# The second stage of a fused vision tower rewritten: both halves of a turn routed in one set of wider steps

**Trace summary.** The page is one execution under the profiler, slowest core; times in us unless marked ns, Lnnn a source line. Parts: engine busy times, 40 slices in busy tenths (PEclk is TensorE's granted clock), DMA queues, the critical chain, the costliest instruction groups (busy, mean ns, idle before and its releaser), DMA issues. The chain is left out here.

```text
span 1045.3 us, 15596 instructions
## 1 busy us (share of the span) xinstructions
PE 743.4 (71%) x3791; PEld 488.6 (47%) x3792; DVE 514.1 (49%) x1357; ACT 315.6 (30%) x554; POOL 470.2 (45%) x467
## 2 busy tenths in 40 slices
PE   4799999999996677555775405777777187677760
PEld 3234433443443454343553405666666176566650
DVE  0254664574565488888888852232222133232220
ACT  0134343443443223212222102333333043333330
POOL 1021122022112034465444652777777637777774
PEclk9999999999998876677776756899888688988885
DMA  9976876695500921111111114554544143333320
GB/s 179 194 139 117 144 140 110 111 172 99 90 0 1 192 68 46 50 61 50 46 42 46 62 54 113 151 154 150 156 148 146 41 121 102 102 104 99 101 79 7
DMA packets 118113, 104.19 MB, mean 100 GB/s; under 512 B 27471, under 2 KB 111894, under 8 KB 118089
## 3 DMA queue, kind: packets, MB, share of 16 engines
q1 hardware_dynamic: 99400, 73.80, 34.4%
q0 software_dynamic: 17888, 29.93, 8.3%
q10 hardware_dynamic: 800, 0.16, 0.2%
HBM read 70.53 MB, written 35.43 MB: 101 GB/s over the span
## 5 line engine op out<-in xcount | busy, mean ns | idle before, releaser
L687 POOL DMA_INDIRECT routed_rows<-rows,bslot x128 | 129.6, 1013 | 156.4 <-DVE bids L902 85.1
L1159 POOL DMA_INDIRECT routed_rows<-cx x144 | 142.2, 988 | 62.1 <-issue 40.3
L1163 POOL DMA_INDIRECT out_dram<-cx x144 | 143.1, 994 | 59.5 <-issue 41.2
L451 PE MATMUL tok<-xb,M 128*64 128x512 f32 x512 | 131.1, 622 | 10.8 <-DMA xb<-in_x_dram 10.8
L1256 PE MATMUL ct<-cst,cx 128*128 128x128 f32 x288 | 50.0, 299 | 116.1 <-DMA cx<-routed_rows 116.1
L271 POOL TENSOR_TENSOR x<-keys,s 128x512 f32<-128x512 f32 x16 | 25.7, 1614 | 228.8 <-ACT q L331 228.8
L1209 DVE TENSOR_TENSOR chid<-cgl,ch 128x512 f32<-128x512 f32 x72 | 49.6, 688 | 159.7 <-ACT cgl L1181 159.7
L1231 PE MATMUL cyp<-w3s,chT 128*128 x576 | 96.2, 319 | 9.7 <-issue 5.8
L1201 DVE TENSOR_TENSOR cwy<-cyp,cx 128x256 f32<-128x256 f32 x72 | 30.6, 425 | 128.9 <-PE cyp L1231 128.7
L1248 PE MATMUL ch<-w12h,cxT 128*128 x288 | 91.5, 343 | 3.2 <-ACT cxT L1186 1.5
L1256 PEld LDWEIGHTS ct<-cst,cx 128*128 128x128 f32 x288 | 32.8, 148 | 128.5 <-DMA cx<-routed_rows 128.3
(11 more groups left out here) (192 smaller groups left out, 1308.3 us busy)
## 6 DMA issues: line engine op xcount, KB each, us to landing
cx<-routed_rows SPq DMA_DIRECT2D x288, 98.0 KB
xb<-in_x_dram SPq DMA_DIRECT2D x32, 576.0 KB, 9.7
xb<-in_x_dram SPq DMA_DIRECT2D x32, 512.0 KB, 7.9
routed_rows<-pad SPq DMA_DIRECT2D x2, 1666.0 KB, 16.2
routed_rows<-cx POOLq DMA_INDIRECT x144, 2.5
out_dram<-cx POOLq DMA_INDIRECT x144, 2.2
xb<-in_x_dram SPq DMA_DIRECT2D x32, 64.0 KB, 7.7
w<-in_L_ffn_w_dram SPq DMA_DIRECT2D x4, 512.0 KB, 9.8
```

Source lines behind the costliest of these rows:

```text
L451: last = pe.matmul(S[half][g * D:(g + 1) * D, :].rearrange("p (m v) -> p m v", v=V), M[:, hh, q, :], xb[:, half, g, hh:hh + 8, q * V:(q + ...
L687: pool.indirect_dma_start(out=xs[0], out_offset=bass.IndirectOffsetOnAxis(ap=slot[:, c, t:t + 1], axis=0), in_=rows[c][:, t, :], in_offset ...
L1159: pool.indirect_dma_start(out=xs[1], out_offset=bass.IndirectOffsetOnAxis(ap=xt[j][:, t, NEXT:NEXT + 1].bitcast(U32), axis=0), in_=xt[j][: ...
L1163: pool.indirect_dma_start(out=out_rows, out_offset=bass.IndirectOffsetOnAxis(ap=xt[j][:, t, ID:ID + 1].bitcast(U32), axis=0), in_=xt[j][:, ...
```

**Starting point.**

| what | value |
|---|---|
| time, median of 3 (lowest to highest) | 1045.14 us (1044.08 to 1047.03) |
| the profiled execution, its time / its span | 1047.1 us / 1045.3 us |
| busy over the span: TensorE, VectorE, GpSimd, ScalarE | 71%, 49%, 45%, 30% |
| mean granted clock of TensorE, as a share of full speed | 0.842 |

**Computes.**

```python
h = tok(x, W)                        # 16 x 1024 tokens of 64 features
# test-time layer: K, V, gates -> gradients of Ws, bs -> one AdamW step -> nWs, nbs
def _lmm(Ws, bs, x):
    for i in range(2):
        x = x + silu(x @ Ws[i] + bs[i])
    return x
h = h + _lmm(nWs, nbs, layernorm(h) @ Wq)
# mixture of 16 experts, the best two of each token
logits = layernorm(h) @ gate_w + gate_b
top_probs, top_idx = top_k(softmax(logits), 2)
h = h + sum over the two picks of p_e * ((silu(x2 @ w1[e]) * (x2 @ w2[e])) @ w3[e])
```

**Change tried.** In stage two VectorE treats the two halves of a turn together from the normalisation on: one inverse root, one top-two selection on 256 columns, one scan, one set of slots. The five short operations on labels and weights become fewer. H is no longer added by VectorE: TensorE adds it into the same PSUM tile as the network's output (`t_head`), and VectorE and ScalarE read it there. The query matrix is multiplied into the updated weights once (`nWq`), so that the network starts from X; the query term of the result is a matmul of its own. The sixteen scatters of a turn wait for the slots of both halves. A row has one more element (SLOT). The low part of the expert weights is made at the end of the stage in eight operations, not in each turn. In stage one each 128x128 gradient matmul becomes two of 64x64, one for each batch entry.

```diff
-HI, LO, ACC, WT, NEXT, ID, ROW = 0, D, 2 * D, 3 * D, 3 * D + PICKS, 3 * D + PICKS + 1, 3 * D + PICKS + 2
+HI, LO, ACC, WT, SLOT, NEXT, ID, ROW = 0, D, 2 * D, 3 * D, 3 * D + PICKS, 3 * D + PICKS + 1, 3 * D + 2 * PICKS, 3 * D + 2 * PICKS + 1
...
                     def grad(c, slot, lhs, rhs, name):
                         for b in range(BLK):
-                            cols = slice(b * 128, (b + 1) * 128)
-                            last = pe.matmul(GB[:, slot, :], lhs[:, c, cols], rhs[:, c, cols],
-                                             start=(c == 0 and b == 0), stop=(c == 1 and b == BLK - 1))
+                            for g in range(G):
+                                cols = slice(b * 128 + g * D, b * 128 + (g + 1) * D)
+                                last = pe.matmul(GB[g * D:(g + 1) * D, slot, :], lhs[:, c, cols], rhs[:, c, cols],
+                                                 start=(c == 0 and b == 0), stop=(c == 1 and b == BLK - 1))
...
+                    for r in range(2):
+                        pool.wait_ge(s["ready"], two_turns * 2 + (r + 1))
+                        pool.wait_ge(s["kept"], two_turns * 4 + (2 * r + 2))
                         pool.sem_inc(s["go"], 1)
-                        for t in range(NT):
+                        for t in range(NT2):
...
+                def turn(it, two_turns, r, more):
...
+                    if more:
+                        for c in range(2):
+                            fetch(it + 1, c, it * 2 + (c + 1))
+                    square(0)
+                    if more:
+                        silu("s0", s0, XB, "z0", 0, it + 1, 0)
+                        silu("s0", s0, XB, "z0", 0, it + 1, 1)
+                    square(1)
+                    keep(0)
+                    keep(1)
+                    if more:
+                        silu("s1", s1, ZB, "z1", 1, it + 1, 0)
+                        silu("s1", s1, ZB, "z1", 1, it + 1, 1)
...
-                        step("h2", c, dve.tensor_tensor(Hc(c), Hc(c), Bk[c][1][:, :], ALU.add))
...
+                        step("msum", c, dve.tensor_reduce(half(msum, c), tiles(TB[c][:, :]), AX.X, ALU.add))
...
+                        inverse_root(dve, var[:, :], std[:, :], rstd[:, :], s["rstd"], it * ROOT_STEPS)
+                        for c in range(2):
+                            step("x2", c, dve.tensor_tensor(tiles(xt[:, c, :]), tiles(xt[:, c, :]), bc(half(rstd, c)), ALU.mult))
...
+                        step(p + "ge", 0, dve.tensor_tensor(tiles(ge[:, :], NE), tiles(L[:, :], NE), bc(m[:, :], NE), ALU.is_equal))
...
+                        dve.wait_ge(s["LG"], it * 2 + 2)
+                        step("L", 0, dve.tensor_tensor(tiles(L[:, :], NE), tiles(GB[:, 0:NT2 * NE], NE), per_e(gb[:, :]), ALU.add))
...
+                        step("scan", 0, dve.tensor_tensor_scan(SC[:, :], mask, OH[:, :], 0.0, ALU.mult, ALU.add))
...
                     centre(0)
                     centre(1)
...
+                    normalise()
+                    split()
+                    picks()
+                    count()
+                    label()
+                    slots()
...
+                for e in range(0, NE, 2):
+                    dve.tensor_tensor(w12l[:, e:e + 2, :], w12[:, e:e + 2, :], w12h[:, e:e + 2, :].bitcast(F32), ALU.subtract)
...
+                    pe.matmul(TB[c][:, :], ident, H[:, bass.ds(it, 1), c, :].rearrange("p a n -> p (a n)"), start=True, stop=False)
                     for b in range(BLK):
                         cols = slice(b * 128, (b + 1) * 128)
...
+                        pe.matmul(TB[c][:, cols], bx[:, c, cols], wkq[:, WQ, :], start=False, stop=False)
...
+                    if more:
+                        z_0(it + 1, 0)
+                        z_0(it + 1, 1)
+                        z_1x(0)
+                        z_1x(1)
+                        z_1s(it + 1, 0)
+                        z_1s(it + 1, 1)
+                        t_head(it + 1, 0, it)
                     t_x(0)
...
+                    t_x(1)
                     logits(0)
...
                     logits(1)
                     if more:
...
+                        t_rest(it + 1, 0)
+                        t_head(it + 1, 1, it)
+                        t_rest(it + 1, 1)
+                    ranks()
...
+                pe.matmul(ZB[1][:, 0:256], wqT[:, :], nW[:, :, :].rearrange("p l n -> p (l n)"), start=True, stop=True).then_inc(folded, 1)
```

More of the change, by code:

```diff
@@ L47 @@
 OROWS = OG * 2 * NF
-_CONST = dict(ident=128, fold=128, tri=128, ids=2 * NT, mask=REGIONS * NT, keys=NE, first=REGIONS,
+_CONST = dict(ident=128, fold=128, tri=128, ids=2 * NT, mask=REGIONS * 2 * NT, keys=NE, first=REGIONS,
               incl=REGIONS, tile=NTILES, expert=PICKS, origin=PICKS, dft=OG * LEN)
@@ L609, in phase_b @@
         ones = sb("ones", [128, 128], BF16, at=a)
[L610 to L619, removed]
+        cnt = sb("cnt", [128, REGIONS], BF16, at=a)
+        bx, s0, s1, xt, sq, x2 = (two(n) for n in "bx bs0 bs1 bxt bsq bx2".split())
+        rows = [sb(f"rows{r}", [128, NT2, ROW], at=a) for r in range(2)]
+        msum, vsum, var, std, rstd, m1, m2, dm, th, km = (sb(n, [128, NT2], at=a) for n in
+                                                          "bm bv bvar bstd brstd bm1 bm2 bdm bth bkm".split())
@@ L621, in phase_b @@
+        L, ge = (sb(n, [128, NT2 * NE], at=a) for n in "bL bge".split())
+        OH, SC, SL = (sb(n, [128, REGIONS * NT2], at=a) for n in "bOH bSC bSL".split())
+        base = sb("bbase", [128, REGIONS], at=a)
+        slotf = sb("bslotf", [128, PICKS * NT2], at=a)
+        ids = sb("bids", [128, NT2], at=a)
         pack = sb("pack", [128, 2, D + 1], at=a)
         x0 = sb("gx0", [128, D], at=a)
+        wqT = sb("wqT", [128, 128], at=a)
+        nWq = sb("nWq", [128, 2, 128], at=a)
         gr, par, den, mag = (sb(n, [128, 2, D + 1], at=a) for n in ("gr", "par", "den", "mag"))
-        P = ps("gfold", a, (128, 2, CH // 2))
@@ L625, in phase_b @@
[L625 to L628, removed]
+        ZB = [ps(f"bz{c}", a) for c in range(2)]
+        TB = [ps(f"bt{c}", a) for c in range(2)]
+        XB = [ps(f"bxz{c}", a) for c in range(2)]
+        GB = ps("bgate", a)
+        RB = ps("brank", a)
+        g_vec, g_pe, g_zero, folded, wq_in = sem("g_vec"), sem("g_pe"), sem("g_zero"), sem("g_fold"), sem("g_wq")
@@ L629, in phase_b @@
         w_in, w_in2, z, z2, v0 = sem("bw_in"), sem("bw_in2"), sem("b_zero"), sem("b_gate_in"), sem("b_set")
-        s = {n: sem("b_" + n) for n in ("Q q z0 s0 z1 s1 T sq rstd Tx x2T LG th RK slot kept w_hi v go go_sum".split())}
+        s = {n: sem("b_" + n) for n in "x z0 s0 z1 s1 T sq rstd Tx x2T LG th RK ready kept w_hi v go".split()}
         sent = [sem("b_sent0"), sem("b_sent1")]
@@ L658, in _ @@
                         sp.dma_start(w12[rs, :, k * HID:(k + 1) * HID], w.rearrange("e d h -> d e h")).then_inc(w_in, 16)
-                for c in range(2):
-                    sp.sem_inc(free[c], 1)
+                for r in range(2):
+                    sp.sem_inc(free[r], 1)
                 sp.wait_ge(z, 5)
@@ L664, in _ @@
                                  pad[:, :].unsqueeze(1).to_broadcast([128, NE + 1, ROW])).then_inc(pads, 16)
[L665 to L668, removed]
+                with sp.Fori(0, PAIRS // 2, 1) as two_turns:
+                    for r in range(2):
+                        sp.wait_ge(sent[r], (two_turns + 1) * (16 * NT2))
+                        sp.sem_inc(free[r], 1)
                 sp.wait_ge(pads, 16 * PICKS)
@@ L679, in _ @@
                 pool.memset(pad[:, NEXT:], 2.0).then_inc(z, 1)
[L680 to L684, removed]
+                with pool.Fori(0, PAIRS // 2, 1) as two_turns:
+                    for r in range(2):
+                        pool.wait_ge(s["ready"], two_turns * 2 + (r + 1))
+                        pool.wait_ge(s["kept"], two_turns * 4 + (2 * r + 2))
@@ L685, in _ @@
                         pool.sem_inc(s["go"], 1)
-                        for t in range(NT):
+                        for t in range(NT2):
                             pool.indirect_dma_start(
[L688 to L691, removed]
+                                out=xs[0], out_offset=bass.IndirectOffsetOnAxis(ap=rows[r][:, t, SLOT:SLOT + 1].bitcast(U32), axis=0),
+                                in_=rows[r][:, t, :], in_offset=None).then_inc(sent[r], 16)
@@ L693, in _ @@
+                for r in range(2):
+                    pool.wait_ge(sent[r], 16 * NT2 * (PAIRS // 2))
             @block.scalar
             def _(act):
[L695 to L706, removed]
@@ L708, in turn, with fetch, silu @@
-                def turn(it, more):
-                    k, kf = Counts(act, it), Counts(act, it, 1)
-                    for c in range(2):
+                def fetch(it, c, T_done):
+                    if T_done is not None:
+                        act.wait_ge(s["T"], T_done)
```

(165 more changed lines are left out.)

200 lines of the change are left out of this document (46 added, 154 removed).

**After the run.** Change in run time: -6.4%.

The kernel after took 979.48 us (median of 4, 978.13 to 980.80), the kernel before 1044.62 us (median of 4) on the same chip: ratio 0.9361, 95% interval 0.9346 to 0.9376, so 65 us faster. The profiled execution took 980.8 us, its span is 979.0 us.

The account below looks back on a forecast made before the run. The prediction took VectorE to bound stage two. Eight turns saving some 62 us, less 9 given back, made 53 us less, with stage one even and stage three unchanged: 992 us, range 972 to 1014, faster with chance 0.94.

Parts of the forecast that it names:

- the low part of the weights: Stage two: two remainders leave the turn, saving VectorE about 0.9 us per turn; no cost put at the stage's end.
- What bounds stage two: Stage two: VectorE sets the turn, busy 26.06 of 31.50 us, against TensorE's 21.44 and GpSimd waiting over 11.
- the case that the prediction named against itself: Stage two: TensorE's 21 us in series with VectorE, turn stays 32 us, total about 1068 us; slower had chance 0.04.
- GpSimd's sixteen scatters: Stage two: sixteen scatters need about 20.5 us of GpSimd per turn, staying below the turn.
- What a merged step saves: Stage two, VectorE: merging a pair of operations saves about 0.16 us and a gap, about 0.2 us.
- The root: Stage two, VectorE: one inverse root fewer per turn, eleven steps at 0.166 us and a gap, saves 2.2 us.
- The turn of 24.5 us: Stage two: 9.1 us off each turn, 1 to 2 given back, turn about 24.5 us, eight turns save some 62.
- The wait for both halves' logits: Stage two: selection waits for transposes and logits of both halves, costing 1 to 2 us per turn.
- Stage one taken as even: Stage one: split gradients halve their columns and double their instructions on full TensorE; even, within 8 us.
- What is given back: Around the eight turns: 7 us for scatters after the last slots, 1 to 2 us for the fold; 9 in the sum.
- The tail after the last slots: End of stage two: sixteen scatters, not eight, follow the last slots, eight more at about 1.27 us, costing 7 us.
- the start of stage two: Before the first turn of stage two: the fold costs 1 to 2 us.

**Why the prediction was right, and which terms of it were off.**

**The main cause.** The kernel became 65 us faster because a turn of stage two fell from 32.35 to about 22.8 us, and it did so because VectorE's chain, which sets that turn, became shorter: over the eight turns VectorE's busy time fell from 217.85 to 157.96 us. In the traces the eight turns gave 71.0 us, stage one 11.2, and 15.9 were given back around them. Undoing parts of it in the new kernel shows what carries it: with two inverse roots a turn again it took 22.7 us more, with the expert selection in halves again 13.7 us more. In the old kernel, moving the second half's rank matmuls (they count the rows of each region) ahead in TensorE's queue took off 14.6 us by itself. The rest of the 71 us is read from the traces only: the adds of H, sixteen at 0.684 us and 1.8 us of waits behind them, and the low part of the weights, fourteen steps that made VectorE busy for 5.4 us, make some 18 us; the merged steps of scan, slots and labels the remainder; the new waits for logits (10.1 us) and squares (3.7 us) go against it. These parts overlap and don't add up exactly.

**What bounds stage two: right.** The prediction said VectorE, not TensorE or GpSimd. TensorE's work did not come to stand in series with VectorE's chain, the case that the prediction named against itself: VectorE waits for it, by the logits, 10.1 us in the eight turns. With six short steps fewer on VectorE in each turn the new kernel took 9.5 us less; with more steps it took more, and with the selection in halves GpSimd's pause ahead of a turn's first scatter, 0.9 to 2.1 us in the new kernel, grew to 3.8. GpSimd's sixteen scatters were put at 20.5 us a turn and below the turn; with the six steps fewer GpSimd ran without a pause and took 21.2 us, so it stands about 1.6 us behind the turn of 22.8.

**What a merged step saves: right in kind, a little large.** It put a merged pair at 0.2 us. A step takes 292 ns on 128 columns and 426 on 256, so a pair saves about 0.16 us; undoing the twelve pairs of the selection cost 13.7 us, or 0.14 us a pair and turn. VectorE: DVE Perf Modes in the Trainium skill, section "The TRN2 errata", gives (N + 151) / 0.96 ns for an fp32 tensor-tensor add of N columns, stated for 512 and 2048; by it an estimate is 291 ns for 128 columns and 424 for 256. The trace agrees, with 292 and 426 ns. The root gave more than its term: 2.2 us a turn were forecast for the eleven steps, and two roots again cost 2.8, as TensorE's part of the chain became slower too.

**The turn of 24.5 us: a term was missing.** The prediction took 9.1 us of VectorE's steps off a turn, added 1 to 2 us for a new wait, and so had the eight turns save 62 us; they saved 71.0. The steps in all came out near the forecast: VectorE's busy time fell by 59.9 us and the short gaps between its steps by about 9, which is 8.6 us a turn. What the sum left out are VectorE's waits in the old kernel. It waited 17.0 us in stage two for rank matmuls, most of it because those of the second half stood behind transposed sums of the next turn on TensorE: with that order alone changed, the wait fell to 5.6 us. In the new kernel they come last in TensorE's turn, VectorE waits for none of them, and about 2 us a turn are saved that pay for the new waits.

**The wait for both halves' logits: right.** It was put at 1 to 2 us a turn; the trace has 10.1 us in eight turns, with 3.7 us for the squares, and the old kernel's list shows neither.

**Stage one taken as even, within 8 us: wrong.** The split of the gradient matmuls alone made the old kernel 9.4 us faster (ratio 0.9910, 0.9886 to 0.9935). The prediction counted columns and instructions and took them to cancel; the two 64-column halves write different partitions and ran side by side, 7 ns apart in the trace. TensorE's busy time for them fell from 4.32 to 2.64 us a turn, in a stage where TensorE is full. TensorEngine Tiling (Array Packing) in the Trainium skill, section "Theoretical Speedup", gives up to twofold for dimensions up to 64; here it was 4.32 / 2.64 = 1.6.

**What is given back: too small.** The tail after the last slots was put at 7 us more and measured 10.8; the start of stage two at 1 to 2 us more and measured 3.8. For the tail the prediction counted the eight further scatters. It counted the low part of the weights as a saving of the turns and put nothing for it at the stage's end. But there those eight operations ran back to back for 4.89 us, and one scatter lasted 4.94 us beside them in place of 0.97. With a gap between the operations the longest scatter there took 1.44 us, and stage three began 28.0 us after the last slots in place of 30.9, where the old kernel had 20.1. At the start, VectorE's first step on the first turn waits 12.2 us for TensorE where it waited 9.0, and the folded matrix comes before that; how the 3.8 us divide was not tried.

So the sum came out 12.5 us above the measured time. By the spans of the traces the eight turns gained 9 us more than forecast and stage one 11 us that were put at nothing; tail, start and stage three took back 7 us more. Stage one apart, the errors nearly cancel, 55 us gained against 53 forecast, and that is luck: a wait that was left out stands against a cost that was left out.

**What to carry to other kernels.**

When an engine's chain sets a loop's turn, add up its waits as well as its operations: the one that ends last may be a place in another engine's queue. Here a change of order in two lines took off 14.6 us, where undoing the merge of the inverse roots cost 22.7. Merging short operations pays their fixed cost once, but the merged step waits for both of its inputs, here 10.1 us for logits. Work that is moved off a chain to the end of a stage can still hold up what ends that stage, as one scatter of 4.94 us in place of 0.97 shows.

**What the runs showed of the hardware.**

A row of two-input operations on VectorE without a wait between them (eight of 128x512, 4.89 us) held one GpSimd scatter for 4.94 us; with a semaphore wait after each, four scatters beside them took 1.15 to 1.44 us. SBUF — State Buffer in the Trainium skill, section "Who interferes with whom", states that a VectorE instruction with two SBUF inputs contends with a GpSimd instruction that reads SBUF; the trace agrees, with the lengths above. No run tried operations with one input in their place.

TensorE's mean granted clock in the eight turns was 0.70 before and 0.86 after (1.00 is 2.4 GHz, 0.50 is 1.2 GHz), with TensorE busy for 154.15 of 255.43 us and for 133.64 of 184.39. How much of the gain the higher clock gave was not separated. With two inverse roots again TensorE waited 1.8 to 2.3 us in each turn between the two halves' transposes, and the sixteen logit matmuls behind that pause took 3.46 us in six of eight turns (over one such stretch the granted clock was 0.50); in the new kernel, without the pause, they took 1.97 us in six of eight. So eleven short steps on VectorE cost 22.7 us, and not only the 17 or so that their own time makes: the chain they lengthen passes through TensorE. That the pause brought the clock down is read from these turns; no run changed it alone.
